# Gated attention with feed-forward attention on one core: input order, query pipeline, selection by transposes, and feed-forward steps inside the context loop

### Which function is being tuned?

```
x = x + tanh(g_xattn) * xattn(layernorm(x), ctx, Wq, Wk, Wv)
x = x + tanh(g_ffn)  * ffn(layernorm(x), W_gate, W_qkv)

xattn:  q = x @ Wq.T                       # x (32,56,256), 32 heads of 8
        kv = interleave(ctx @ Wk.T, ctx @ Wv.T)   # ctx (32,1500,256)
        q, k = rmsnorm(q), rmsnorm(k)      # per head
        out = softmax(q k^T * 8**-0.5) @ v
ffn:    gating = softmax(x @ W_gate.T)     # 16 experts, top 1
        q, k, v = split(x @ W_qkv.T)
        k_shared, v_shared = those of the top expert (v times its gate)
        out = softmax(causal(q k_shared^T / 4)) @ v_shared   # 16 heads of 16
```

### What does the change do?

Five things are edited together.

1. Inputs: the two gates and the query and gate weights are issued ahead of the first half of the tokens. The second half of the tokens, and all behind it, waits until the first half has landed, and the feed-forward weights are issued behind the first context tiles.
2. Queries: two chunks (not three) are made ahead of the loop, and a chunk's estimate, its norm and its low part now lie one, two and three iterations behind its projection; `q_sb` has four buffers.
3. Selection: it moves from the end of unit 12(t+1) to the end of the next unit, and uses 8 transposes in place of 16 matmuls, into two banks (XC and Y; for the last tile S) with one copy each.
4. Feed-forward: steps -4, -3 and -2 run at the end of units 189, 190 and 191 of the loop; only steps -1 to 15 are left behind it. The second layer norm's statistics of the first 15 tiles move to units 185 and 186, and in the last units all scores of the fourth kind go to S.
5. Buffers of the feed-forward part share memory with `q_sb`.

```diff
-        Q_ALONE = 3
-        FIRST = Q_ALONE - CHUNKS - 1
+        Q_ALONE = 2
+        FIRST = Q_ALONE - CHUNKS
...
+        def sel_banks(t):
+            return ((XC, 0), (Y, VW)) if t < PAIRS - 1 else ((S[:, 0], 0), (S[:, 1], VW))
+        def early_ffn(u):
+            return NU - 3 <= u < NU
+        NORMED_AT = (PAIRS - 1) * TILES + 5
         def fourth(T):
-            return XK if T % 2 else S[:, 3]
+            return XK if T % 2 and T < 2 * (NU - AHEAD_P) else S[:, 3]
...
# sync: order of the inputs
-            load_tokens(0)
-            sp.dma_start(wn_q[:], wq...) ; sp.dma_start(wn_g[:], w_gate)
             gates x2
+            sp.dma_start(wn_q[:], wq...) ; sp.dma_start(wn_g[:], w_gate)
+            load_tokens(0)
             sp.dma_start(wn_kv[:, 0], wk...) ; sp.dma_start(wn_kv[:, 1], wv...)
+            sp.wait_ge(ld_x[0], 64)
             load_tokens(1)
-            sp.dma_start(wn_qkv[:], w_qkv...)
...
                 load(u)
+                if u == 0:
+                    sp.dma_start(wn_qkv[:], w_qkv...)
...
# scalar, ahead of the loop
-            for c in range(Q_ALONE):
-                rows_out(c)
-                if c > 0:
-                    queries_estimate(c - 1)
-                    queries_hi(c - 1)
-                queries_out(c)
+            rows_out(0)
+            queries_out(0)
+            rows_out(1)
+            queries_estimate(0)
+            queries_out(1)
# scalar, in the loop
+                if c - 1 > 0 and is_chunk(c - 1):
+                    queries_estimate(c - 1)
                 if is_chunk(c):
                     rows_out(c)
-                if is_chunk(c - 1):
-                    queries_estimate(c - 1)
                 if is_pair(u + AHEAD_P):
                     drain_projection(u + AHEAD_P, 1)
-                if is_chunk(c - 1):
-                    queries_hi(c - 1)
+                if is_chunk(c - 2):
+                    queries_hi(c - 2)
...
+                if u == NORMED_AT:
+                    norm_estimate(act, 2)
+                if early_ffn(u):
+                    ffn_step(u - NU - 1, u - NU - 1)
+            for u in range(-1, PAIRS):
+                ffn_step(u, u)
...
# vector
             def end_got(t):
-                dve.wait_ge(sel_done, t + 1)
                 if t > 0:
                     dve.wait_ge(att_done, t)
-                nc.vector.tensor_copy(got[:], Y[:, 0:H * VW]).then_inc(got_done, 1)
+                for b, (bank, shift) in enumerate(sel_banks(t)):
+                    dve.wait_ge(sel_done, 2 * t + b + 1)
+                    nc.vector.tensor_copy(sums[:, 16 * b:16 * b + 16],
+                                          bank[:, 0:512].rearrange("p (h r) -> p h r", r=32)[:, :, shift:shift + VW]
+                                          ).then_inc(got_done, 1)
...
# vector, in the loop: queries_norm(c - 2) and queries_lo(c - 3) ahead of the keys;
# end_got(t) in the unit after, between keys_norm and keys_hi
...
# tensor
             def select(t):
                 pe.wait_ge(pvs_ready, 2 * t + 2)
-                pe.wait_ge(y_free, min(TILES * (t + 1) + AHEAD_P + 1, NU))
-                for h in range(HQ):
-                    a = h - max(at for at, _ in SLOTS if at <= h)
-                    tail = nc.tensor.matmul(
-                        Y[:, h * SEL_W:(h + 1) * SEL_W], pvs[:, h].rearrange("p b n -> p (b n)"),
-                        ident[:].rearrange("p (i r) -> p i r", r=32)[:, :, a * VW:a * VW + VW],
-                        start=True, stop=True)
-                tail.then_inc(sel_done, 1)
+                pe.wait_ge(ctl_ready, min(TILES * (t + 1) + AHEAD_T + 2, NU))
+                pe.wait_ge(y_free, min(TILES * (t + 1) + AHEAD_P + 2, NU))
+                for b, (bank, shift) in enumerate(sel_banks(t)):
+                    for n in range(4):
+                        l = 4 * b + n
+                        slot = l - max(at for at, _ in SLOTS if at <= l)
+                        base = n * P + shift - slot * VW
+                        tail = nc.tensor.transpose(bank[:, base:base + P], pvs[:, l].rearrange("p b n -> p (b n)"),
+                                                   ident[:])
+                    tail.then_inc(sel_done, 1)
...
             for u in range(FIRST, NU + 1):
+                if t >= 0 and u % TILES == 2:
+                    pe.wait_ge(got_done, 2 * t + 1)
                 if is_pair(u + AHEAD_T):
                     context_transpose(u + AHEAD_T)
                 if is_chunk(c):
                     queries_rows(c)
-                if t >= 0 and u % TILES == 1:
-                    pe.wait_ge(got_done, t + 1)
+                if t >= 0 and u % TILES == 2:
+                    pe.wait_ge(got_done, 2 * t + 2)
...
-                if t >= 0 and u % TILES == 0:
+                if t >= 0 and (u % TILES == 1 or u == NU):
                     select(t)
                 if is_chunk(c):
                     queries_project(c)
-            ffn_tensor(pe)
+                if early_ffn(u):
+                    ffn_step(u - NU - 1, u - NU - 1)
+            for u in range(-1, PAIRS):
+                ffn_step(u, u)
```

More of the change, by code:

```diff
@@ L35 @@
 AHEAD_P, AHEAD_N, AHEAD_T = 4, 3, 5
-SEL_W = 4 * VW
 VB = 12
@@ L93, in gated_attention_kernel @@
         xn_t = sb("xn_t", [P, 2, CT, IC, P])
-        q_sb = sb("q_sb", [P, 2, CT * H, DH])
+        q_sb = sb("q_sb", [P, 4, CT * H, DH])
         q_ms = sb("q_ms", [P, CT * H])
@@ L129, in gated_attention_kernel @@
         att = sb("att", [P, H, DH])
-        xn2 = sb("xn2", [P, D])
-        xt2 = sb("xt2", [P, IC, P])
+        xn2 = q_sb[:, 2, 0:H].rearrange("p h d -> p (h d)")
+        xt2 = q_sb[:, 2, H:2 * H].rearrange("p (c h) d -> p c (h d)", c=IC)
         qt2 = sb("qt2", [P, 2, 2, P])
@@ L155, in gated_attention_kernel @@
         ry = sb("ry", [P, FH])
-        yo = sb("yo", [P, FH, FD])
+        yo = q_sb[:, 3, 0:H].rearrange("p (h e) d -> p h (e d)", h=FH)
         ld_q, ld_kv, ld_qkv, ld_gates, ld_pad = map(sem, (
@@ L240, in norm_rows @@
                     pool.wait_ge(f_t1, t)
-                nc.gpsimd.tensor_scalar(xn2[:], xs[:, t + 1], mv[:, 1, t, 0:1], rst[:, 1, t:t + 1],
+                nc.gpsimd.tensor_scalar(xn2, xs[:, t + 1], mv[:, 1, t, 0:1], rst[:, 1, t:t + 1],
                                         ALU.subtract, ALU.mult).then_inc(f_xn, 1)
@@ L259, in add_out @@
                 pool.wait_ge(f_yo, t + 1)
-                nc.gpsimd.tensor_tensor(xs[:, t + 1], xs[:, t + 1], yo[:].rearrange("p h d -> p (h d)"), ALU.add
+                nc.gpsimd.tensor_tensor(xs[:, t + 1], xs[:, t + 1], yo.rearrange("p h d -> p (h d)"), ALU.add
                                         ).then_inc(f_out, 1)
@@ L323, in x_out @@
                 act.wait_ge(f_t1, T + 1)
-                nc.scalar.copy(xt2[:], x_ctx).then_inc(f_xt, 1)
+                nc.scalar.copy(xt2, x_ctx).then_inc(f_xt, 1)
             def probs_out(T):
@@ L353, in step @@
             def step(u, U):
-                if u == -2:
+                if u == 0:
                     norm_estimate(act, 3)
@@ L369, in step @@
                     gate_exp(U + 3)
-            ffn_steps(act, step)
+            return step
         def ffn_vector(dve):
@@ L429, in finish @@
                     dve.wait_ge(f_out, T)
-                nc.vector.tensor_tensor(yo[:], got[:, :, 0:FD], ry[:].rearrange("p (h o) -> p h o", o=1)
+                nc.vector.tensor_tensor(yo, got[:, :, 0:FD], ry[:].rearrange("p (h o) -> p h o", o=1)
                                         .broadcast_to((P, FH, FD)), ALU.mult).then_inc(f_yo, 1)
@@ L439, in step @@
                     finish(U)
-                if u == -2:
+                if u == 0:
                     norm_root(dve, 3, 9)
-            ffn_steps(dve, step)
+            return step
         def ffn_tensor(pe):
@@ L449, in x_transpose @@
                 pe.wait_ge(f_xn, T + 1)
+                if T == 0:
+                    pe.wait_ge(ctl_ready, NU)
                 for c in range(IC):
@@ L458, in project2 @@
                 else:
-                    pe.wait_ge(got_done, PAIRS)
+                    pe.wait_ge(y_free, NU)
+                    pe.wait_ge(z_free, NU)
+                    pe.wait_ge(exp_fourth, 2 * (NU - AHEAD_P))
                 for c in range(IC):
@@ L484, in score2 @@
                     pe.wait_ge(f_sdif, T)
+                else:
+                    pe.wait_ge(got_done, 2 * PAIRS)
                 for c in range(2):
@@ L533, in step @@
                     weigh2(u, U)
-            ffn_steps(pe, step)
+            return step
         block = stack.enter_context(nc.Block())
@@ L551, in load_tokens @@
                     sp.dma_start(xs[HALF * j + N:HALF * j + HALF, to], batches[j, 0:HALF - N, at]).then_inc(ld_x[part], 16)
-            load_tokens(0)
-            sp.dma_start(wn_q[:], wq.rearrange("(r p) i -> p r i", p=P)).then_inc(ld_q, 16)
-            sp.dma_start(wn_g[:], w_gate).then_inc(ld_q, 16)
```

(109 more changed lines are left out.)

### What did one profiled run look like?

One profiled execution on the slowest core, in us unless ns is written; L12 is line 12 of the kernel. 1 busy time (PEld: TensorE's weight loads), 2 busy tenths in 40 slices (PEclk: granted clock), 3 DMA queues, 4 the chain that ended last, 5 costly groups with the idle time before them and its releaser, 6 DMA issues.

```text
span 1378.1 us, 61589 instructions
## 1 busy us (share of the span) xinstructions
PE 1303.8 (95%) x26218; PEld 1007.1 (73%) x26218; DVE 923.7 (67%) x1799; ACT 1150.8 (84%) x2388; POOL 655.9 (48%) x1475
## 2 busy tenths in 40 slices
PE   4679999999999999999999999999999999987997
PEld 3457777777777777777777777777777777765775
DVE  7566676766666666666676767676666666653886
ACT  3559899898989898989898989989898989874555
POOL 3354454544544454545454545455444545442443
PEclk9889999999999999999999999999999999998999
DMA  6479667995689677967796779767776788660000
GB/s 145 79 135 136 128 139 136 123 140 126 135 120 143 128 133 120 140 133 135 120 137 126 144 130 132 139 128 137 124 138 129 134 125 141 129 101 1 15 19 25
DMA packets 478891, 163.54 MB, mean 119 GB/s; under 512 B 425227, under 2 KB 478619, under 8 KB 478622
## 3 DMA queue, kind: packets, MB, share of 16 engines
q1 hardware_dynamic: 478622, 159.61, 67.6%
HBM read 52.86 MB, written 1.84 MB: 40 GB/s over the span
## 4 chain that ended last, share of the span: by engine, by line
PE 87%; ACT 5%; issue 3%; DVE 2%; POOL 2%; DMA 1%; SPq 0%; POOLq 0%; ACTq 0%
PE PV L1136 21%; PE Y L1099 20%; PE XK L1099 19%; PE S L1121 9%; PE XC L1060 7%; PE Y L1150 2%; ACT prob L780 2%; PE Y L469 2%; PE PV L515 1%; PE S L489 1%; PE XK L465 1%; PE S L504 1%; DMA gates<-in_g_ffn_dram 1%; ACT v L762 1%; PE S L1081 1%
## 5 line engine op out<-in xcount | busy, mean ns | idle before, releaser
L780 ACT ACTIVATE prob<-S 125x1344 f32<-125x1344 f32 x384 | 498.1, 1297 | 2.2 <-PE S L1121 2.2
L652 POOL COPY kp<-kp 128x1024 f16<-128x1024 f16 x192 | 200.6, 1045 | 310.2 <-DVE kp L956 310.2
L1136 PE MATMUL PV<-prob,v 125*27 125x168 f32 (+1 forms) x9216 | 336.6, 294 | 0.5 <-ACT prob L780 0.5
L1136 PEld LDWEIGHTS PV<-prob,v 125*27 125x27 f32 (+1 forms) x9216 | 259.1, 104 | 37.7 <-ACT prob L780 0.7
L921 DVE TENSOR_TENSOR ctl<-XC,cth 128x512 fp32r<-128x512 f32 x192 | 132.7, 691 | 152.2 <-ACT cth L709 152.2
L1121 PEld LDWEIGHTS S<-q_t,kt 32*128 32x128 f16 x10752 | 113.4, 91 | 130.9 <-issue 129.1
L938 DVE TENSOR_TENSOR khat<-kc,kr 128x512 f32<-128x512 f32 x192 | 152.6, 795 | 29.1 <-POOL kr L645 19.0
L1121 PE MATMUL S<-q_t,kt 32*128 32x56 f16 x10752 | 154.5, 184 | 16.8 <-issue 8.0
L926 DVE COPY kc<-XK 128x256 f32<-128x256 f32 x192 | 81.6, 425 | 128.4 <-ACT ksq L767 128.4
L638 POOL TENSOR_TENSOR kmh<-kme,c_half 128x64 f32<-128x64 f32 x192 | 66.2, 345 | 166.6 <-ACT kr L774 166.6
L1099 PE MATMUL Y<-w_hi,cth 128*128 128x512 f32 x384 | 142.7, 454 | 1.3
(11 more groups left out here) (151 smaller groups left out, 2275.4 us busy)
## 6 DMA issues: line engine op xcount, KB each, us to landing
cx<-in_ctx_dram SPq DMA_DIRECT2D x384, 125.0 KB
kt<-kp SPq DMA_TRANSPOSE x384, 4.0
xs<-in_x_dram SPq DMA_DIRECT2D x4, 448.0 KB
out_dram<-xs SPq DMA_DIRECT2D x32, 56.0 KB
wn_qkv<-in_L_ffn_W_qkv_dram SPq DMA_DIRECT2D x1, 768.0 KB, 11.1
xs<-in_x_dram SPq DMA_DIRECT2D x4, 64.0 KB
wn_q<-in_L_xattn_Wq_dram SPq DMA_DIRECT2D x1, 256.0 KB, 7.6
wn_kv<-in_L_xattn_Wk_dram SPq DMA_DIRECT2D x1, 256.0 KB, 7.2
```

The lines of the kernel that those rows point to most:

```text
L652: nc.gpsimd.tensor_copy(parts[:, :, 2:4], parts[:, :, 0:2]).then_inc(kp_done, 1)
L780: nc.scalar.activation(dst, S[0:MT, 0:3, 0:CHUNKS_K * N], ACT.Exp, scale=DH ** -0.5).then_inc(exp_main, 1)
L1136: tail = nc.tensor.matmul(PV[32 * quad:32 * quad + heads * VW, at * N:(at + heads) * N], v9[0:MT, T % VB, h * VW:(h + heads) * VW], prob[0 ...
```

### How fast was the old version?

| | |
|---|---|
| time, median of 3 runs | 1384.29 us (1379.42 to 1387.55) |
| the profiled execution's own time | 1379.85 us |
| its span | 1378.1 us |
| PE (TensorE) busy | 1303.8 us (95%) |
| ACT (ScalarE) busy | 1150.8 us (84%) |
| DVE (VectorE) busy | 923.7 us (67%) |
| POOL (GpSimd) busy | 655.9 us (48%) |
| chain that ended last, by engine | PE 87%, ACT 5%, issue 3%, DVE 2%, POOL 2%, DMA 1% |

### Faster or slower?

Change in run time: -3.2%.

The changed kernel took 1339.37 us (median of 4 runs, 1334.84 to 1341.59), the kernel before 1383.26 us beside it (4 runs, 1379.42 to 1387.55). The ratio is 0.968, with a 95% interval of 0.964 to 0.972.

The account below looks back on a forecast made before the run. The prediction took TensorE to bound the context loop, its main work unchanged. Start 17, selections 15 and tail 12 us sum to 44 us, so 1384 less 44 is 1340 us, range 1320 to 1361 us.

Parts of the forecast that it names:

- the start: Query chunks ahead of and early in the loop: entry some 5 us sooner plus 12 us over six iterations, together 17 us.
- the selections: End of each token tile: about 1.5 us over plain units in place of 2.57, 1.0 us less, 15 times: 15 us.
- the tail: Behind the context loop: three feed-forward filling steps go into the last units, for 12 us saved.
- VectorE's reads of the banks: At each selection: reads should hide mostly behind the other transposes, within a boundary cost of about 1.5 us.
- the loop entered some 5 us sooner: Start: with gates first, no longer waiting 8.91 us for them, the context loop is entered some 5 us sooner.
- the six iterations to the first scores: First loop iterations: about 7.3 us each in place of 9.3, with the norm behind its projection: 12 us.
- three filling steps of 6 us: Feed-forward filling steps, some 6 us each, move into the last units, which stretch by about 2 us each.
- The way to the other side: Late VectorE selection reads cost 2 to 3 us per boundary, early steps save nothing, start gives nothing: 1400 us; slower 0.03.

### Why the total was right and its terms were not

The forecast was 1340 us, from 17 us at the start, 15 us at the selections and 12 us at the tail, 44 us in all. Measured were 1339.4 us and 43.9 us. The direction and the size stand; the split doesn't. The selections gave about twice their term, the start and the tail about half of theirs, and that the sum came within 1 us is luck.

**The main cause of the gain is the selection of the heads' sums at the end of each token tile.** With the new selection alone in the kernel before, 1383.76 us became 1349.51 us (34.3 us, ratio 0.975). With the old selection put back into the changed kernel, 1339.4 us became 1375.81 us, 36 us more, or 40 us by the ratios to the kernel before (0.997 against 0.968). Both directions agree that the selection is worth 34 to 40 us, and all else 4 to 10 us.

**The selection term was mis-sized: 15 us forecast, 34 us measured.** The step said that a boundary (the end of a token tile in the loop) would cost 1.5 us over plain units in place of 2.57. It costs 1.05 us where nothing disturbs it, for two reasons.
- The instructions: 16 matmuls (1.92 to 1.99 us) became 8 transposes (1.03 us). Each takes 0.12 to 0.13 us in either form, though the matmuls write 36 columns and the transposes 128; the old form was paid by instruction, not by column. The program asks for 8 matmuls, and the trace shows 16, each with a weight load of its own (0.19 us each, under the others). The forecast was near in this, with 0.8 us saved against 0.96 measured. With the matmuls kept, but a unit later as in the change, the kernel took 1358.78 us.
- The waits: the forecast left about 0.3 us for VectorE's reads of the banks. There is none in the chain: the read of XC runs beside the transposes into Y, and that of Y beside the context transposes. TensorE's wait for ScalarE to copy PV out (0.43 us a boundary) fell away because a unit passes first. With the transposes in the old place, where that wait is back, a boundary costs 1.55 us and the kernel took 1346.78 us.

That makes 15 times 1.52 us, 23 us, if no boundary is disturbed; the 15 took 19.3 us in the changed kernel's trace, not 15.8, since some cost up to 1.9 us, for a reason that stays open. The Trainium skill (TensorE: Matmul & The Clock Gate, Terms) says that the transpose mode is four times as fast for FP32. The traces of this case don't test that, since the two forms differ in size: they show half the instructions, with 128 columns each against 36, in 1.03 against 1.99 us.

**A further part of the selection's worth lies in the granted clock, which the sum left out.** In the kernel before three stretches of 3.4 us inside the loop are at half clock (1.2 GHz). Each begins 2 to 3 us after the start of a selection, where TensorE had stood 0.43 us for ScalarE, then run the small matmuls for 1.98 us, and then transposed the context for 0.64 us while VectorE copied the sums. The chain of waits of the kernel before at the third boundary (L795 copies PV out, L1150 is the selection, L962 the copy of its sums, L1099 the projection):

```profile
310.42 0.43 ACT pvs L795
310.85 0.04 issue
310.89 1.99 PE Y L1150 x16
312.88 0.02 issue
312.90 0.47 DVE got L962
313.37 0.04 issue
313.42 2.63 PE Y L1099 x6
316.05 1.99 PE XK L1099 x6
```

and the stretch at half clock in it, by engines:

```profile
313.80:317.20 3.40, 3.40 (x10) 2.63 (x9) 2.90 (x7) 1.22 (x5) 1.73 (x2) 0.50 0.08 25
```

The projection into Y that takes 1.66 us after a selection took 2.63 us. At half clock 3.4 us hold 1.7 us of work at full clock, so the three stretches cost at most 5.1 us. With the 23 us above, that comes to 28 us, and the trace with the new selection alone shows the loop from unit 3 to 186 shorter by 29.0 us.

The trace with the old selection put back has two such stretches in the loop. The five traces with transposes have none, also the one with the transposes in the old place, where the wait of 0.43 us is back; nor has the one with the matmuls a unit later, where that wait is gone. So the clock fell only where the wait and the small matmuls stood together, at 5 of 30 boundaries, and at none of 90 others. With one trace of each mixed form, that the pair of them is the cause isn't shown; what is shown is that the stretches came and went with the old selection in its old place.

The medians of the timed runs differ by more than the traces, 34.3 us for the new selection alone, and where the last 5 us lie isn't shown. Their mean granted clock was 0.972 (median of 7) in the kernel before and 0.979 with the new selection alone on the same chip, and 0.979 with the old selection put back against 0.989 in the changed kernel. As an estimate, time lost to the clock is (1 - clock) times the time, were TensorE the limit throughout: 39 against 29 us in the first pair, 30 against 15 in the second. That is 10 to 14 us, and a loose upper bound: the mean also counts the start and the tail, where TensorE often stands. The two traces of the first pair even point the other way, with mean clocks of 0.980 before and 0.978 with the new selection, and yet the second took 30.5 us less.

**The start was over-sized: 17 us forecast, about 8 found.** Unit 3 began its exponents at 111.7 and 109.8 us in the two traces with the old query pipeline, and at 99.5 to 104.7 us in the six with the new one. Two steps failed. The forecast had the loop entered some 5 us sooner, with the gates loaded first. It was entered 6.4 us sooner (31.39 us against 37.74), but not by the gates: with the old order of the inputs it was entered at 30.48 us, and the kernel took 1337.18 us, the same as the changed kernel within the runs' spread. The gates were the last of several transfers, and putting them first made the tokens land 1.95 us later. What is left as the cause is that one chunk less is made ahead of the loop. And the six iterations to the first scores, forecast at 7.3 us each, came out as 8.2 us (80.74 less 31.39, by 6). Near their end the chain leads over the queue that issues the transposing transfers, 1.2 to 2.9 us each, and then over one whose landing took 6.52 us and for which ScalarE waited. The query pipeline was never put back by itself; that the 8 us are its own follows only from what the other runs leave over. A part of them is clock: up to unit 3 the granted clock was 0.88 and 0.89 in the two traces with the old pipeline, 0.92 or 0.93 in five of the new ones, and 0.97 in the changed kernel's, which is also the one that reached unit 3 first. What more than two buffers for the query parts would give was not tried.

**The tail was over-sized: 12 us forecast, at most 2 from the early steps.** The forecast took 18 us off the gap between the context loop and the feed-forward part by moving three filling steps of 6 us into the last units, and stretched those by 2 us each. With all feed-forward steps behind the loop again the kernel took 1338.49 us, the same within the runs' spread. Both sizes failed, the saving most: moving the three steps shortened the gap by 10.9 us (24.3 to 13.4), 3.6 us a step in place of 6, and stretched the last units by 8.6 us (31.9 to 40.5), 2.9 us a step in place of 2. The units have idle slots, but a filling step is a chain through several engines with 3.1 us of projections on TensorE even at full clock (0.36, 0.99 and 1.72 us in the feed-forward part's own chain), and the granted clock was low there (0.67 in the unit of 10.5 us), so a step lay partly in line with the exponents, not beside them. From the start of unit 186 to the end the changed kernel's trace is 5.9 us shorter than that of the kernel before, and 3.9 us of this are there without the early steps too. They may lie with the statistics and scores that the change also moved; that wasn't tested alone.

The way to the other side, VectorE reading the selection late and holding up transposes and projection, didn't occur in any trace. In the traces with two reads of one bank each neither read is on the chain; with the matmuls at the same place and one read of Y, TensorE waited 0.18 us for it.

### What carries over to other kernels?

When a bound engine must pause for something that recurs, look at all it pays there: the instructions (count them in the trace, not in the program), the chain ahead, the read behind, and the granted clock in the units that follow. Moving the operation one iteration later removed a wait of 0.43 us, and splitting its output over two banks whose reads each lie under other work came with the end of one of 0.18 us. Work moved into a stage that looks idle should be costed at that stage's clock and along its own chain, and what it frees behind should be taken from the length of the gap that it leaves; here three steps took 8.6 us where they saved 10.9. And a total that comes out right says little about its terms: only the runs that take the parts out one by one showed that two terms were twice too large and one half too small.

### What did the runs show of the hardware?

- An FP32 matmul of 36 columns and an FP32 transpose of 128 columns cost the same per instruction in the trace, 0.12 to 0.13 us (1.99 us for 16, 1.03 us for 8), and each such matmul of the program is two instructions.
- A loop in which TensorE is busy to 99% can still lose its clock: 3.4 us at half clock after three of 15 selections in one trace, and after two in another, where TensorE stood still only for 0.43 us ahead of the small matmuls and for up to 0.18 us behind the context transposes that follow them. No such stretch followed 8 transposes (five traces), with or without the wait of 0.43 us, nor the same matmuls without it (one trace). Runs of the same kernel differed in mean granted clock by 0.011 (0.968 to 0.979), and in time by 11.4 us (1387.72 and 1376.30 us), in step with it.
